# Attention scores in quarters of the TensorE array, with a half-tile causal cut

**Profile.** How to read it: one execution, slowest core, us unless ns; L and a number is a source line. 1 busy time by engine, 2 the same in 40 slices (tenths; PEclk the granted TensorE clock), 3 DMA queues, 4 the chain that set the end, 5 groups by cost and what they waited for, 6 DMA issues and landing times.

```text
span 1035.2 us, 30681 instructions
## 1 busy us (share of the span) xinstructions
PE 1018.6 (98%) x8982; PEld 870.7 (84%) x8982; DVE 736.6 (71%) x3149; ACT 879.3 (85%) x3049; POOL 625.2 (60%) x907
## 2 busy tenths in 40 slices
PE   6899999999999999999999999999999999999998
PEld 5688888888888888888888888888888888888887
DVE  4777777677777777767767776776777777677664
ACT  4888888888888888888888888888888888888885
POOL 1666566666566656566665666665666566666654
PEclk9899999999999999999999999999999999999999
DMA  4000000000000000000000000000000000000000
GB/s 132 7 7 12 12 6 10 6 11 10 11 5 11 5 10 11 10 6 6 10 11 10 6 10 6 10 10 11 5 11 5 10 11 10 6 6 10 6 7 12
DMA packets 22478, 12.43 MB, mean 12 GB/s; under 512 B 3568, under 2 KB 21744, under 8 KB 22384
## 3 DMA queue, kind: packets, MB, share of 16 engines
q1 hardware_dynamic: 22384, 11.55, 3.9%
HBM read 7.35 MB, written 4.19 MB: 11 GB/s over the span
## 4 chain that ended last, share of the span: by engine, by line
PE 97%; ACT 1%; DMA 1%; issue 0%; SPq 0%; DVE 0%; DVEq 0%; ACTq 0%
PE ps_s L308 19%; PE ps_o L350 18%; PE ps_s L318 16%; PE ps_w L368 9%; PE ps_t L273 8%; PE ps_t L275 6%; PE ps_t L274 6%; PE ps_x L273 4%; PE ps_x L275 4%; PE ps_x L274 4%; PE ps_w L404 2%; PE ps_x L394 1%; PE ps_w L376 1%; DMA bv_b<-in_bv 1%; PE ps_x L412 1%
## 5 line engine op out<-in xcount | busy, mean ns | idle before, releaser
L774 POOL TENSOR_TENSOR p_sb<-p_sb,inv 128x256 f32<-128x256 f32 (+1 forms) x512 | 413.7, 829 | 321.2 <-DVE inv L510 317.1
L674 ACT ACTIVATE p_sb<-p_sb,low 128x128 f32<-128x128 f32 (+1 forms) x1024 | 457.1, 453 | 71.2 <-DVE low L519 70.6
L519 DVE CUSTOM_DVE_ANT_0 p_sb<-ps_s,mask 128x128 f32<-128x128 f32 (+1 forms) x1024 | 301.0, 350 | 139.1 <-PE ps_s L308 128.2
L308 PE MATMUL ps_s<-qk 64*128 64x128 f32 (+1 forms) x2048 | 205.6, 340 | 0.2 <-ACT qk L686 0.2
L674 ACT ACTIVATION_READ_ACCUMULATOR p_sb<-p_sb,low 128x1 f32 x1024 | 201.3, 197 | 0.0
L350 PE MATMUL ps_o<-pt_sb,v_sb 128*64 128x256 f32 (+1 forms) x2048 | 194.7, 332 | 0.2 <-DVE pt_sb L505 0.2
L350 PEld LDWEIGHTS ps_o<-pt_sb,v_sb 128*64 128x64 f32 x2048 | 126.7, 136 | 79.2 <-issue 41.7
L318 PE MATMUL ps_s<-ident,p_sb 128*128 128x128 f32 x1536 | 188.6, 273 | 0.0
L318 PEld LDWEIGHTS ps_s<-ident,p_sb 128*128 128x128 f32 x1536 | 171.1, 140 | 0.3 <-issue 0.3
L308 PEld LDWEIGHTS ps_s<-qk 64*128 64x128 f32 x2048 | 146.7, 189 | 26.3 <-ACT qk L686 6.2
L273 PE MATMUL ps_t<-xt_hi,wqk_hi 128*128 128x256 f32 x512 | 157.7, 308 | 5.8 <-ACT qk L686 5.8
(11 more groups left out here) (85 smaller groups left out, 1400.6 us busy)
## 6 DMA issues: line engine op xcount, KB each, us to landing
xin<-in_x SPq DMA_DIRECT2D x32, 128.0 KB, 2.1
out<-res SPq DMA_DIRECT2D x32, 128.0 KB, 1.8
wqt<-in_wq_t SPq DMA_DIRECT2D x2, 256.0 KB, 3.1
wkt<-in_wk_t SPq DMA_DIRECT2D x2, 256.0 KB, 4.2
wv_f<-in_wv SPq DMA_DIRECT2D x1, 512.0 KB, 5.8
bv_b<-in_bv SPq DMA_DIRECT2D x1, 512.0 KB, 7.7
wo_f<-in_wo SPq DMA_DIRECT2D x1, 512.0 KB, 5.0
lvt<-in_leaf_values_t SPq DMA_DIRECT2D x1, 128.0 KB, 4.2
```

Of the source, the lines that this page charges most:

```text
L308: last = nc.tensor.matmul(ps_s[i][h][:, lo:hi], qk[i][d, 0, t * P:(t + 1) * P], qk[i][d, 1, 0:hi - lo], start=True, stop=True)
L519: last = V.tensor_tensor_reduce(p_sb[p % PBUF][:, h, lo:hi], ps_s[p % 2][h][:, lo:hi], mask[:, lo:hi], 1.0, MASKED, ALU.add, ALU.min, low[ ...
L674: last = A.activation(p_sb[p % PBUF][:, h, lo:hi], p_sb[p % PBUF][:, h, lo:hi], ACT.Exp, bias=low[p % LBUF][:, h, t:t + 1], scale=-1.0, ac ...
L774: last = G.tensor_tensor(s[:, :, lo:hi], s[:, :, lo:hi], r[:, :, t:t + 1].to_broadcast([P, 2, hi - lo]), ALU.mult)
```

**Starting point.**

| | before |
|---|---|
| time, median of 3 | 1036.28 us |
| the profiled execution's own time | 1037.04 us |
| its span in the trace | 1035.2 us |
| TensorE busy | 1018.6 us (98%) |
| TensorE weight loads | 870.7 us (84%) |
| ScalarE busy | 879.3 us (85%) |
| VectorE busy | 736.6 us (71%) |
| GpSimd busy | 625.2 us (60%) |
| granted TensorE clock, mean | 0.996 |

**Computes.**

```python
xn = layernorm(x)
# attention
Q = einsum('hmd,bsm->bshd', W_Q, xn) + b_Q      # K and V alike
QK = einsum('bqhd,bkhd->bhqk', Q, K)
soft = softmax(where(causal, -inf, QK) / 8)      # key position > query position is masked
attn = einsum('bhqk,bkhd->bqhd', soft, V)
att = einsum('em,bqe->bqm', W_O, attn.reshape(32, 256, 1024)) + b_O
# tree
gate = sigmoid((xn @ Wq.T) @ routers.T)          # 255 nodes
ffn = (leaf_probabilities(gate) @ leaf_values) @ Wout_w.T + Wout_b    # 256 leaves, depth 8
out = x + att + ffn
```

**Change tried.** The score products of a pair are cut from 4 to 8: each has 64 queries and the keys up to its own half tile, and writes 64 partitions. The mask is prepared for the exchanged order, in which tile 0 holds tokens 64-127 on partitions 0-63 and tokens 0-63 on partitions 64-127; x and out are moved with two transfers a row instead of one so that the order in the arrays outside stays. The corner of tile 0 that is no longer written (64 queries, 64 keys) is covered by the mask. All sizes behind the scores are as before. Four of the eight products of a pair now raise `s_done`.

```diff
--- before.py
+++ after.py
@@ -5,6 +5,8 @@
 
 def attention_and_tree_ffn(nc, x, wq_t, wk_t, wv, wo, bq_t, bk_t, bv, bo, ffn_wq, routers_t,
                            leaf_values_t, wout_t, wout_b, out):
+
+
 
 
 
@@ -16,6 +18,7 @@
     BATCH, SEQ, DM = x.shape
     HEADS, _, DH = wv.shape
     P = 128
+    HALF = P // 2
     QT = SEQ // P
     PAIRS = HEADS // 2
     E = HEADS * DH
@@ -43,8 +46,10 @@
     LAST = SLOTS + O_LAG
     PBUF, TBUF, LBUF = 8, 4, 4
 
-    x_v = x.rearrange("b (t p) m -> b p t m", p=P)
-    out_v = out.rearrange("b (t p) m -> b p t m", p=P)
+
+    x_v = x.rearrange("b (u p) m -> b p u m", p=HALF)
+    out_v = out.rearrange("b (u p) m -> b p u m", p=HALF)
+    halves = ((slice(0, HALF), slice(1, 3)), (slice(HALF, P), slice(0, 4, 3)))
 
     with ExitStack() as ctx:
         def sb(name, shape, dt=f32):
@@ -178,6 +183,7 @@
 
         qk_done = sem("qk_done")
         qk_kept = sem("qk_kept")
+        scores_begun = sem("scores_begun")
         s_done = sem("s_done")
         low_made = [sem("low_made0"), sem("low_made1")]
         exp_done = sem("exp_done")
@@ -222,14 +228,16 @@
             def load_x(b, turn):
                 wait(sp, res_made, b - 1, turn, 2)
                 row = b if turn is None else turn * 2 + b
-                sp.dma_start(xin[b % 2][:], x_v[bass.ds(row, 1)].rearrange("b p t m -> (b p) t m"))\
-                    .then_inc(x_in[b % 2], 16)
+                for parts, u in halves:
+                    sp.dma_start(xin[b % 2][parts, :, :], x_v[bass.ds(row, 1), :, u, :]
+                                 .rearrange("b p u m -> (b p) u m")).then_inc(x_in[b % 2], 16)
 
             def store(b, turn):
                 wait(sp, out_made, b + 1, turn, 2)
                 row = b if turn is None else turn * 2 + b
-                sp.dma_start(out_v[bass.ds(row, 1)].rearrange("b p t m -> (b p) t m"), res[b % 2][:])\
-                    .then_inc(stored[b % 2], 16)
+                for parts, u in halves:
+                    sp.dma_start(out_v[bass.ds(row, 1), :, u, :].rearrange("b p u m -> (b p) u m"),
+                                 res[b % 2][parts, :, :]).then_inc(stored[b % 2], 16)
 
             load_x(0, None)
             for i in range(2):
@@ -260,7 +268,7 @@
                     load_x(b + 3, None)
                 store(b, None)
             for i in range(2):
-                sp.wait_ge(stored[i], 16 * BATCH // 2)
+                sp.wait_ge(stored[i], 2 * 16 * BATCH // 2)
 
         w_banks = [ps_s[0][0], ps_s[0][1], ps_s[1][0], ps_s[1][1]]
 
@@ -294,6 +302,10 @@
                                             start=True, stop=True)
                 last.then_inc(lw_made, 1)
 
+
+            FIRST_TILE = ((0, 0, (0, P), 0), (1, 1, (HALF, P), 0))
+            SECOND_TILE = ((1, 3, (0, 2 * P), P), (0, 2, (0, 3 * HALF), P))
+
             def scores(p, turn):
                 i = p % 2
                 wait(pe, qk_kept, p + 1, turn, PLOOP)
@@ -302,12 +314,17 @@
                 for h in range(2):
 
                     wait(pe, pt_kept[h], p - 2 * (T_LAG + 1) + 1, turn, PLOOP)
-                for t, (lo, hi) in enumerate(((0, P), (P, BLOCKS))):
-                    for h in range(2):
-                        d = slice(h * DH, (h + 1) * DH)
-                        last = nc.tensor.matmul(ps_s[i][h][:, lo:hi], qk[i][d, 0, t * P:(t + 1) * P],
-                                                qk[i][d, 1, 0:hi - lo], start=True, stop=True)
-                last.then_inc(s_done, 1)
+                pe.sem_inc(scores_begun, 1)
+                for products in FIRST_TILE, SECOND_TILE:
+                    for c, queries, keys, at in products:
+                        for h in range(2):
+                            d = slice(h * DH, (h + 1) * DH)
+                            last = nc.tensor.matmul(ps_s[i][h][c * HALF:(c + 1) * HALF, at + keys[0]:at + keys[1]],
+                                                    qk[i][d, 0, queries * HALF:(queries + 1) * HALF],
+                                                    qk[i][d, 1, keys[0]:keys[1]], start=True, stop=True)
+                            if products is SECOND_TILE:
+
+                                last.then_inc(s_done, 1)
 
             def transpose_probabilities(p, turn):
                 wait(pe, p_scaled, p + 1, turn, PLOOP)
@@ -512,7 +529,7 @@
             def mask_scores(p, turn):
                 wait(dve, pt_done[1], p - PBUF + 1, turn, PLOOP)
                 wait(dve, exp_done, p - LBUF + 1, turn, PLOOP)
-                wait(dve, s_done, p + 1, turn, PLOOP)
+                wait(dve, s_done, 4 * (p + 1), turn, 4 * PLOOP)
                 dve.sem_inc(waits_over, 1)
                 for h in range(2):
                     for t, (lo, hi) in enumerate(((0, P), (P, BLOCKS))):
@@ -522,7 +539,7 @@
                     last.then_inc(low_made[h], 1)
 
             def row_stats(b, turn):
-                wait(dve, x_in[b % 2], 16 * (b // 2 + 1), turn, 16)
+                wait(dve, x_in[b % 2], 2 * 16 * (b // 2 + 1), turn, 2 * 16)
                 wait(dve, xn_made, b, turn, 2)
                 for t in range(QT):
                     last = V.bn_stats(stats[:, t, :], xin[b % 2][:, t, :])
@@ -681,7 +698,7 @@
                 n, i = p % PAIRS, p % 2
                 wait(act, qk_done, p + 1, turn, PLOOP)
 
-                wait(act, s_done, p - 1, turn, PLOOP)
+                wait(act, s_done, 4 * (p - 1), turn, 4 * PLOOP)
                 A.activation(qk[i][:, 0, :], ps_t[:, 0:SEQ], ACT.Identity, bias=nbq[:, n:n + 1], scale=-SCALE)
                 A.activation(qk[i][:, 1, :], ps_t[:, SEQ:2 * SEQ], ACT.Identity, bias=bkt[:, n:n + 1])\
                     .then_inc(qk_kept, 1)
@@ -761,11 +778,18 @@
             def make_mask():
                 G.memset(mask[:], 0.0).then_inc(zeros_set, 1)
                 pool.wait_ge(zeros_set, 1)
-                G.affine_select(out=mask[:, 0:P], in_=mask[:, 0:P], compare_op=ALU.is_ge, fill=MASKED, base=0,
-                                pattern=[[-1, P]], channel_multiplier=1)
-                G.affine_select(out=mask[:, 2 * P:3 * P], in_=mask[:, 2 * P:3 * P], compare_op=ALU.is_ge,
-                                fill=MASKED, base=0, pattern=[[-1, P]], channel_multiplier=1)\
-                    .then_inc(mask_made, 1)
+
+                G.memset(mask[HALF:P, 0:HALF], MASKED).then_inc(zeros_set, 1)
+                pool.wait_ge(zeros_set, 2)
+                for i, (parts, cols) in enumerate(((slice(0, HALF), slice(0, HALF)), (slice(HALF, P), slice(HALF, P)),
+                                                   (slice(0, P), slice(2 * P, 3 * P)))):
+                    last = G.affine_select(out=mask[parts, cols], in_=mask[parts, cols], compare_op=ALU.is_ge,
+                                           fill=MASKED, base=0, pattern=[[-1, cols.stop - cols.start]],
+                                           channel_multiplier=1)
+                    if i < 2:
+                        last.then_inc(zeros_set, 1)
+                        pool.wait_ge(zeros_set, i + 3)
+                last.then_inc(mask_made, 1)
 
             def scale_probabilities(p, turn):
                 wait(pool, inv_made, p + 1, turn, PLOOP)
@@ -808,11 +832,11 @@
                         last.then_inc(leaf_made, 1)
 
             def residual(b, turn):
-                wait(pool, x_in[b % 2], 16 * (b // 2 + 1), turn, 16)
+                wait(pool, x_in[b % 2], 2 * 16 * (b // 2 + 1), turn, 2 * 16)
                 wait(pool, xn_made, b + 1, turn, 2)
                 if b == 0:
                     pool.wait_ge(out_bias_made, 1)
-                wait(pool, stored[b % 2], 16 * (b // 2), turn, 16)
+                wait(pool, stored[b % 2], 2 * 16 * (b // 2), turn, 2 * 16)
                 G.tensor_tensor(res[b % 2][:], xin[b % 2][:],
                                 out_bias[:, None, :].to_broadcast([P, QT, DM]), ALU.add).then_inc(res_made, 1)
```

**After the run.** The edit saved 2.8% of the run time.

The kernel takes 1007.57 us (median of 4 runs, 1004.85 to 1008.84) against 1036.19 us before (median of 4 runs, 1035.66 to 1036.85): a ratio of 0.9717, 95% interval 0.9706 to 0.9729, 28.6 us less.

What follows compares the result with a forecast made beforehand. TensorE was taken to bound the kernel. Score blocks shorter by 0.25 us in 128 slots gave 32 us, taken as 28 us for a fixed start and doubled instructions: 1008 us, range 1002 to 1045 us.

Steps and rivals of the forecast that it cites:

- The bound: Whole kernel: TensorE, busy 1018.6 of 1035.2 us and 97% of the last-ending chain, sets the time; shortening its stream shortens the kernel.
- Four at once: Score block of each slot: all four array quarters run together, so 640 columns take 1.26 us instead of 1.51 us.
- The rival of two at a time: Score block: only two quarters run together, 2.52 us, 1.01 us more a slot, kernel near 1165 us; slower had chance 0.32.
- the milder one, a limit on the rate of instructions: Score block: doubled instructions limit the rate, half as severe, kernel near 1050 us; slower by over 0.2% had chance 0.32.
- The sum: Score blocks: 640 columns at 1.97 ns, 0.25 us less a slot, 32 us over 128 slots, taken as 28 us.
- a fixed start that does not shrink: Score block: part of its 1.51 us stays; with the doubled instructions it lowers the gain from 32 to 28 us.
- twice the instructions: Score quarters: their instructions double; with the fixed start this lowers the gain from 32 to 28 us.
- the split transfers of x and out: Loads and stores of x and out: halved, they lie off the chain; no cost was counted for them.
- The other engines: Beside TensorE: they have room; ScalarE is next at 85%, and a slot shorter by 3% leaves it below 90%.

**Why the prediction was right.**

**The main cause.** The four quarters of TensorE's array (a row half, which belongs to one head, crossed with a column half, which takes 64 queries) stream at the same time, and a block of score products lasts as long as its busiest quarter. A slot is the work on two pairs of heads of one row of the batch, with one such block; there are 128. The change lowered the busiest quarter from 768 to 640 columns a slot, and the block fell from 1.51 us to 1.24 us. With the quarters kept but each given all keys of its tile (768 columns again), the block took 1.46 us and the kernel 1033.38 us; the changed kernel takes 1007.57 us. So 25.8 us of the 28.6 us hang on the busiest quarter's columns.

**The bound.** The prediction began with TensorE, 98% busy and 97% of the chain that ended last, so that what leaves its stream leaves the time. That held: TensorE's busy time fell by 31.7 us (1018.6 to 986.9) and the time by 28.6 us.

**Four at once.** The prediction took it from two blocks of the old trace, one with the array halved by rows and one halved by columns, and said that both at once was not seen in any row. It holds. In the changed kernel four products are in flight at the opening of a block, where there were two. The firmer proof is a run with one column half's products left out altogether: its block took 1.23 us, and the kernel 1005.72 us, 1.9 us under the changed one. The rival of two at a time had asked for 1165 us, and the milder one, a limit on the rate of instructions, for 1050 us; 32 matmul records now fit in 1.24 us, where 16 took 1.51 us. The 1050 us does not follow from its own premise: half of 1.01 us in each of 128 slots is 65 us, which gives about 1101 us, and both rivals lay above the stated range, whose upper end was 1045 us.

The Trainium skill, "TensorEngine Tiling (Array Packing)", sections "Available Configurations" and "Key Properties", lists the 64x64 division as four tiles and says that different tiles can load and multiply in parallel. The run with one column half agrees, 1.23 us with 16 records against 1.24 us with 32 in the changed kernel.

**What the exchange of token halves is for.** With quarters but the tokens in their natural order, the same number of columns is streamed in all, but one column half has 64+192 and the other 128+256 a pair. That kernel took 1033.05 us, with a block of 1.46 us, no better than with all keys. The exchange puts the long quarter of one tile on the column half that has the short one of the other, 128+192 against 64+256, and only so do the dropped keys shorten anything.

**The sum.** The prediction priced a column at 1.97 ns (1.51 us over 768), got a block of 1.26 us and 32 us in all, and took 28 us, with 4 us off for a fixed start that does not shrink and for twice the instructions. The total was right and its parts were not. Between the quarters with all keys and the changed kernel 128 columns cost 0.22 us, 1.72 ns each. The rest of the block's fall, 0.05 us, comes from dividing at unchanged columns: 1037.85 us with undivided products and 1033.38 us with quarters that stream as much. So the fixed opening of the block did shrink, against what was said: the second group of products starts some 0.05 us sooner. The weight loads became 55 ns shorter (187 to 132 ns), which fits, though no run shows it to be the cause. The block alone fell by 0.27 us, 34.6 us over 128 slots, more than the 28 us forecast; the time fell by less because of costs outside the block (next paragraph), which the prediction had at nothing. That 28 us and 28.6 us lie so close is therefore partly luck. As for the instructions, their price is at most the 1.9 us between the changed kernel and the run with half of them.

**What was given back.** The prediction put the split transfers of x and out off the chain. At the start and the end of the kernel they are on it. With them and the exchanged order, but the old products, the kernel took 1037.85 us, 1.7 us over the kernel before. In the traces of these two the bias load that the first work waits for landed 0.60 us later, and the stretch from the last addition to the end of the span grew from 2.3 to 3.2 us, as the last store is issued in two halves (1.25 us) instead of whole (0.37 us). In between the transfers cost nothing: 96 slots in the middle of the kernel (from the 21st score block to the 117th) took 753.76 us in both. And the attention block behind the scores went from 1.45 us to 1.47 us, 2.6 us over 128 slots. It stayed at 1.45 us in every other run, those with 32 records in 1.46 us and with 16 in 1.23 us among them. It appears only with four quarters at 1.24 us; why stays open.

The account by medians: +1.7 us for the transfers, the mask and the order, -4.5 us for dividing, -25.8 us for the busiest quarter's columns (28.2 us by the blocks, 128 x 0.22, less the 2.6 us of the attention block): -28.6 us. For dividing the block alone would give 6.4 us (128 x 0.05); the projections and the output projection of a slot give some 0.015 us back.

The 96 middle slots confirm it, without the start. There the granted clock is 1.00 (2.4 GHz) in every trace, while the first 40 us differ between executions: from 30 to 35 us it was 0.54, mostly the level of 1.2 GHz, in the trace before and 1.00 with all keys, after 5 us in which TensorE had been busy for 2.81 and 1.81 us. The last column is the difference over 96 slots, times 128/96.

| products | 96 slots, us | against the row above, for 128 slots |
|---|---|---|
| before, and undivided with the exchanged order | 753.76 | |
| quarters with all keys, and quarters in natural order | 750.24 | -4.7 us |
| changed kernel | 731.13 | -25.5 us |
| one column half alone | 729.56 | -2.1 us |

**The other engines.** They had room, as forecast. ScalarE went from 85% to 87% of the span; no new wait of size appears on TensorE.

**What to carry to other kernels.**

When products with 64 rows of contraction run two abreast on the row halves, their 128 outputs can be cut by column halves as well, and all four quarters stream at once. Cutting alone gained little here (a block of 1.46 us against 1.51 us), since each column half still streams all the columns. It pays where a quarter can leave columns out, and what it is worth is read from the busiest quarter's columns, not from the sum. Before trimming work in such a layout, lay out the columns of each quarter over one block of the stream, and arrange the data so that they come out level: here the trim was worth nothing until the token halves were exchanged. A reordering that doubles the number of transfers can cost issue time at the two ends, the first loads and the last store, even in a kernel that is bound by TensorE in between. And a forecast that meets the total is still to be checked term by term: here the block shrank more than forecast, and costs outside it that had been put at nothing made up for that.

**What the runs showed of the hardware.**

- A block of score products on one column half costs nearly the same as on both: 1.23 us for 16 records on one column half, 1.24 us for 32 records on both.
- The block follows the columns of its busiest quarter: 1.46 us with 768 columns there, whether the four quarters had 3072 or 2560 in all, and 1.24 us with 640 in each (2560 in all).
- Where 128-column weights were divided into 64-column ones, each load was 55 ns shorter (187 to 132 ns), and a block of unchanged columns 0.05 us shorter (1.51 to 1.46 us).
- Issuing the first load of x in two halves of 64 partitions took 0.74 and 0.61 us, against 0.45 us for the whole; the last store took 1.25 us in two halves, against 0.37 us. The halves also have another access pattern, so that this is not the price of the partition count alone.
